# A graph network on one core: VectorE's comparisons placed by the end of GpSimd's gathers, and 21 of 49 one-hots per loop on VectorE

### Which function is being tuned?

```python
# 6250 nodes, 106250 edges, 128 channels, float32
h = relu(layernorm(x))
# layer 0: per edge a message, per node the maximum
feat = concatenate([h[dst], h[src] - h[dst]], axis=-1)
agg = segment_max(feat @ W.T + b, dst)        # = A[dst] + B[src], B from the second half of W
x = x + relu(agg)
# layer 1: per node the sum of its edges' attributes, then three dense layers
agg2 = segment_sum(edge_attr_128, dst)
x = x + mlp(concatenate([relu(layernorm(x)), agg2, u]))
```

### What does the change do?

VectorE puts the comparison of a step ahead of its maximum and sum, and, in the loops that make one-hots, waits first until GpSimd has ended the second gather after the one whose rows the step uses; each gather signals a new semaphore, `gather_issued`, at its end on the engine. VectorE makes three of each period of seven one-hots instead of two, 21 per loop, and ScalarE 28. The buffers stay 14 one-hots in all: ScalarE has two sets of 4, VectorE 6 single ones.

```diff
-BY_ACT, BY_DVE = 5, 2
-DVE_SPLIT = [(0, 4), (4, 8), (8, 11), (11, 14)]
+BY_ACT, BY_DVE = 4, 3
+DVE_SPLIT = [(0, 6), (6, 11), (11, 16), (16, 21)]
...
+        gather_issued = sem("gather_issued")
...
+        def gathers_before(i, s):
+
+            if isinstance(i, int) and i < FIRST:
+                return (i * SLOTS + s) * CHUNK
+            return (i - FIRST) * (SLOTS * CHUNK - ON_PE) + FIRST * SLOTS * CHUNK + s * CHUNK - max(s - 1, 0)
...
                     pool.indirect_dma_start(
                         gat[:, s, j, :], None, B_rows,
-                        bass.IndirectOffsetOnAxis(ap=src_t[:, k0 + j:k0 + j + 1], axis=0)).then_inc(signals[j], 16)
+                        bass.IndirectOffsetOnAxis(ap=src_t[:, k0 + j:k0 + j + 1], axis=0),
+                        engine_sem=gather_issued).then_inc(signals[j], 16)
...
+            def picks(i):
+
+                return since(i, FIRST - 1) and not (isinstance(i, int) and i == LOOPS - 1)
+
             def beside(i, s, q, j):
 
                 if j == 0 and later(i):
                     dve.wait_ge(counted, i * SLOTS + s - (SLOTS - 1))
                 if j in (0, 2):
                     low_bits(i, s, j // 2)
-                elif j == 4:
+                    return
+                if j == 4:
                     high_bits(i, s)
-                elif j < CHUNK - 1 and since(i, FIRST - 1) and not (isinstance(i, int) and i == LOOPS - 1):
+                if picks(i):
                     if s == 0 and j == 1:
                         dve.wait_ge(keys_in, (i - FIRST + 2) * 16)
                         dve.tensor_copy(key_words[1 - q], keys_sb).then_inc(keys_taken, 1)
                         dve.wait_ge(keys_taken, i - FIRST + 2)
                     lo, hi = DVE_SPLIT[s]
-                    m = lo + (j // 2 if j < CHUNK - 2 else 3)
+                    m = lo + max(j - 2, 0)
                     if m < hi:
                         one_hot(i + 1, 1 - q, m)
 
...
                     else:
                         dve.wait_ge(gathered[s][j], i * 16 + 16)
+                        if picks(i):
+                            dve.wait_ge(gather_issued, gathers_before(i, s) + j + 3)
+                    beside(i, s, q, j)
...
                         ins.then_inc(sum_done[s], 1)
-                    beside(i, s, q, j)
```

### What did one profiled run look like?

The page is one execution under the profiler, slowest core; times in us unless marked ns, Lnnn a source line. Parts: engine busy times, 40 slices in busy tenths (PEclk is TensorE's granted clock), DMA queues, the critical chain, the costliest instruction groups (busy, mean ns, idle before and its releaser), DMA issues.

```text
span 1123.9 us, 19852 instructions
## 1 busy us (share of the span) xinstructions
PE 830.5 (74%) x4986; PEld 506.3 (45%) x4990; DVE 778.1 (69%) x2706; ACT 847.6 (75%) x1250; POOL 826.2 (74%) x835
## 2 busy tenths in 40 slices
PE   6237878887686787877877868778768588952587
PEld 6234434544454454544543535445435344531355
DVE  7796667676665876776758757767577477766675
ACT  4258979788699696996987969959969789820375
POOL 5587777777777777777777777777777777775772
PEclk9668999899899898998998989989989899975699
DMA  8866777777687777976877668768776778774353
GB/s 216 218 178 184 211 228 231 218 231 230 209 237 231 227 213 206 260 225 197 248 233 227 205 196 263 228 199 247 232 225 209 211 242 238 213 241 155 94 152 101
DMA packets 87036, 239.09 MB, mean 213 GB/s; under 512 B 20083, under 2 KB 46171, under 8 KB 73756
## 3 DMA queue, kind: packets, MB, share of 16 engines
q1 hardware_dynamic: 60028, 181.51, 50.9%
q0 software_dynamic: 26768, 56.54, 20.5%
q10 hardware_dynamic: 144, 0.13, 0.0%
HBM read 122.44 MB, written 115.68 MB: 212 GB/s over the span
## 4 chain that ended last, share of the span: by engine, by line
POOL 71%; issue 22%; PE 4%; DMA 1%; DVE 1%; ACT 0%; POOLq 0%; DVEq 0%; ACTq 0%
POOL ring L529 67%; POOL ring L558 3%; PE pM L749 1%; PE pT L740 1%; PE pO L891 0%; DMA X<-x_dram 0%; PE pM L869 0%; PE pH L879 0%; DMA ring<-run_rows,end_i 0%; PE pM L870 0%; DMA B_rows<-AB 0%; DVE stats L939 0%; DMA ring<-B_rows,src_t 0%; DMA run_rows<-fix,fix_i 0%; POOLq L526 0%
## 5 line engine op out<-in xcount | busy, mean ns | idle before, releaser
L529 POOL DMA_INDIRECT ring<-B_rows,src_t x760 | 761.9, 1002 | 240.8 <-issue 231.3
L809 PE MATMUL pM<-edges,AB 128*128 128x384 bf16 x2352 | 604.4, 341 | 0.0
L809 PE MATMUL pM<-edges,tiles 128*128 128x384 bf16 x1176 | 404.6, 344 | 191.2 <-DVE edges L1051 131.1
L1113 DVE SCALAR_TENSOR_TENSOR ring<-ring,drop 128x128 f32<-128x128 f32 x760 | 261.6, 344 | 270.6 <-DMA ring<-B_rows,src_t 193.0
L639 ACT ACTIVATE edges<-edges,ones 128x1920 bf16<-128x1920 bf16 x168 | 318.5, 1896 | 5.5
L809 PEld LDWEIGHTS pM<-edges,AB 128*128 128x128 bf16 x2352 | 240.2, 102 | 151.3 <-issue 27.1
L636 ACT ACTIVATE edges<-w_both,tiles 128x384 bf16<-128x384 f32 x420 | 220.8, 601 | 88.6 <-PE pM L809 86.6
L1125 DVE SCALAR_TENSOR_TENSOR ring<-ring,keep 128x128 f32<-128x128 f32 x832 | 286.7, 345 | 0.0
L809 PEld LDWEIGHTS pM<-edges,tiles 128*128 128x128 bf16 x1176 | 120.4, 102 | 321.6 <-DVE edges L1051 161.6
L636 ACT ACTIVATE edges<-names_more,tiles 128x384 bf16<-128x384 f32 x420 | 220.6, 601 | 14.2 <-PE pM L809 11.1
L1051 DVE TENSOR_SCALAR edges<-pT,tiles 128x384 bf16<-128x384 bf16 x336 | 137.8, 410 | 3.4 <-DVE pT L1083 1.5
(11 more groups left out here) (148 smaller groups left out, 375.6 us busy)
## 6 DMA issues: line engine op xcount, KB each, us to landing
run_rows<-ring SPq DMA_DIRECT2D x103, 1024.0 KB, 5.1
ring<-edge_attr_dram SPq DMA_DIRECT2D x104, 448.0 KB
ring<-B_rows,src_t POOLq DMA_INDIRECT x760, 2.6
ring<-edge_attr_dram SPq DMA_DIRECT2D x104, 60.0 KB
X<-x_dram SPq DMA_DIRECT2D x6, 448.0 KB, 6.7
B_rows<-AB SPq DMA_DIRECT2D x6, 448.0 KB, 3.2
names_more<-pe_names SPq DMA_DIRECT2D x12, 192.0 KB
fix<-pe_keys SPq DMA_DIRECT2D x24, 96.0 KB
```

The source lines that it names most:

```text
L529: pool.indirect_dma_start(gat[:, s, j, :], None, B_rows, bass.IndirectOffsetOnAxis(ap=src_t[:, k0 + j:k0 + j + 1], axis=0)).then_inc(signa ...
L809: mm = pe.matmul(pGT[q], B_parts[part][:, t, :], hot, start=(t == 0 and part == 0), stop=(t == NT - 1 and part == 2))
L1113: ins = dve.scalar_tensor_tensor(out=to[:, 0:D], in0=was[:, 0:D], scalar=drop[:, bass.ds(k0 + j, 1)], in1=rows, op0=ALU.add, op1=ALU.max)
```

### How fast was the old version?

| | |
|---|---|
| time, median of 3 (lowest to highest) | 1126.93 us (1124.47 to 1135.19) |
| the profiled execution: time, span | 1125.7 us, 1123.9 us |
| GpSimd busy | 826.2 us, 74% |
| ScalarE busy | 847.6 us, 75% |
| TensorE busy | 830.5 us, 74% |
| VectorE busy | 778.1 us, 69% |
| DMA, mean over the span | 213 GB/s |

### Faster or slower?

New time over old: 1.0044, so close to no change.

| | before | after |
|---|---|---|
| time, median of 12 runs each | 1126.03 us | 1132.03 us |
| ratio, 95% interval | | 1.0044 [1.0023, 1.0065] |
| the profiled execution: time, span | 1125.7, 1123.9 us | 1133.19, 1131.5 us |
| the 760 gathers, busy in all | 761.9 us | 768.6 us |

What follows compares the result with a forecast made beforehand. GpSimd's gathers were taken to bound the kernel while edges are streamed; half of a 47 us ceiling, some 24 us, was put as saved, with nothing for the added signal: 1127 - 24 = 1103 us, range 1080 to 1136.

Steps and rivals of the forecast that it cites:

- the saving of 24 us: Whole kernel: half of the 47 us ceiling put as saved, some 24 us, from 1127 to 1103 us.
- That GpSimd's gathers bound the kernel: While edges are streamed: 760 gathers at 1002 ns, about 0.3 us between them, are the chain's largest link.
- The ceiling of 47 us, if all gathers took 0.94 us: GpSimd's gathers: 760 times 62 ns would go, 47 us at most.
- That the wait would release the steps at a gather's end, so that half the ceiling is saved: VectorE's steps: comparisons should begin in the 0.3 us gap between gathers; half of 47 us, some 24 us, saved.
- That comparisons cost GpSimd time by their place in a gather: Gathers beside VectorE's bf16 comparisons: 1.40 us with one beginning 0.50 us in; not lengthened with one begun 0.10 us before.
- The way to the other side: One-hot loops: landings release most steps, nothing aligned, 33 comparisons instead of 26; 13 us more, 1140 us; slower-by-over-1% chance 0.13.
- the added signal is free: GpSimd's gathers: the signal added to each is priced at nothing; no row shows it.
- ScalarE's relief off the path: One-hot loops: seven comparisons per loop move from ScalarE to VectorE, 2.9 us VectorE has free; ScalarE's relief gains nothing.

Runs made afterwards that it cites:

- the best order tried: Changed kernel with the wait on the sixth gather, 21 one-hots, and 32 of the maximum's 128 channels ahead of the comparison: 1098.26 us, ratio 0.9731.
- two with a part of the change undone: Changed kernel without VectorE's wait on the gathers' ends: 1131.06 us, ratio 1.0029; changed kernel with 14 one-hots instead of 21: 1121.15 us, ratio 0.9949.

### Why was the prediction wrong?

The main cause of the measured outcome: the wait came too early to do anything, so the gathers went on starting while VectorE ran its maxima and sums, and lost slightly more by it than before. In all nine traces a gather of 105 to 1000 us is lengthened by more than 0.021 us only when it starts while VectorE runs a maximum or a sum whose two operands, the running value and the edge's row or attributes, both lie in SBUF. In the kernel before these are 318 of 688 gathers and 37.4 of the 37.9 us of lengthening; in the kernel after 293 of 684 gathers and 43.1 of 43.8 us. Of all 760 gathers 64 took over 1.2 us before and 77 after. With the second operand of maximum and sum taken from a constant tile in PSUM, and nothing else changed in the kernel before (its result then leaves the rows and attributes out), no gather of the loops took over 0.961 us and the time fell to 0.9654 [0.9614, 0.9693] of it. The measured 1132.03 us lies below the 1136 us at which the predicted range ended only because that range reached past no gain at all; the saving of 24 us did not come.

Point by point:

- **That GpSimd's gathers bound the kernel** was right. The chain stayed with them (71%), and 6.7 us more gather time gave 6.0 us more time.
- **The ceiling of 47 us, if all gathers took 0.94 us**, was right in size. The kernel with the PSUM operand came within 10 ns of that per gather and gained 39 us (0.0346 of the 1126.03 us before).
- **That the wait would release the steps at a gather's end, so that half the ceiling is saved**, is the step that failed. I compared the two gathers of the wait, about 2.5 us, with the longest idle wait of VectorE, 3.9 us, and took the second for an exception. Needed was the distance between the end of a gather and the start of the step that uses its rows, and the timelines before had it: a median of 6.30 us, at least 3.10. Late landings set it: a step before which VectorE had idled for over 0.1 us began at least 4.68 us behind its gather (107 steps of the kernel before), and the steps after it follow in order, with GpSimd gathers ahead by then. In the kernel after no step began less than 0.80 us behind the end it waited for, and with the wait taken out alone the ratio was 1.0029 [1.0014, 1.0045], no different. With the wait on the sixth gather instead of the second it did bind: 528 of 710 gathers then started in a comparison, the gathers' mean fell to 965 ns and the ratio to 0.9778 [0.9757, 0.9798]. That is 25 us saved, close to the 24 forecast, but the agreement is luck: the forecast had another wait and another reason.
- **That comparisons cost GpSimd time by their place in a gather** was a wrong reading of two correct rows. The long gather had a comparison inside it, 0.50 us after its start, and I stopped there. The row that mattered stood above it, in the same timeline of the kernel before:

```profile
526.79 0.41 DVE L1051 TENSOR_SCALAR edges<-pT,tiles 128x384 bf16<-128x384 bf16 x1
527.11 0.34 DVE L1113 SCALAR_TENSOR_TENSOR ring<-ring,drop 128x128 f32<-128x128 f32 x1
527.14 1.40 POOL L529 DMA_INDIRECT ring<-B_rows,src_t  x1 [0.30 <-issue]
527.37 0.35 DVE L1125 SCALAR_TENSOR_TENSOR ring<-ring,keep 128x128 f32<-128x128 f32 x1
```

  The gather started 0.03 us after a maximum. A comparison that runs when a gather starts costs it 0.002 us (121 such gathers before, 190 after). Aligned comparisons fill the instant at which a gather starts and keep maximum and sum out of it. They are not needed for it, though: with the late wait and the comparison put back behind maximum and sum the ratio was 0.9752 [0.9730, 0.9774], and there 613 of 708 gathers started in a maximum or sum, but lost only 0.021 us each. 270 of them started 0.05 to 0.10 us after a maximum that the wait had just released, and lost 0.002. So the late wait spares the gathers in either order, by fixing where in VectorE's work they start.
- **The way to the other side, landings releasing most steps and 33 comparisons per loop instead of 26 costing 13 us**, had the right mechanism in its first half, and its sign came true with 6 us. Its price per comparison has no basis: a comparison as such costs GpSimd nothing. That the seven added ones still cost 11 us without a binding wait (0.9949 [0.9930, 0.9968] with 14 one-hots in the new order, 1.0044 with 21) shows in how deep gathers collide: with 14, 41 gathers took over 1.2 us, with 21, 77. Why the one rhythm of steps hits worse than the other I haven't settled. The same holds for the 0.5% that the new order brought with 14 one-hots.
- **That the added signal is free and ScalarE's relief off the path** was right: the idle time between gathers stayed at 240.8 us, and ScalarE's busy time fell from 847.6 to 719.0 us without any gain that shows.

The Trainium skill, page "SBUF — State Buffer", section "SBUF: two separate sides", says that VectorE and GpSimd share one pair of ports under an exclusive lock, that a VectorE instruction with two SBUF inputs takes it against a GpSimd operation that reads SBUF, and that the loser is blocked until the other is through. This case agrees on which instructions collide: two SBUF operands cost a mean of 0.118 us per gather that starts in them, one SBUF and one PSUM operand 0.001. It does not agree on how long the loser is blocked. Gathers that started 0.05 to 0.10 us after a sum of 0.34 us had begun lost 0.114 us on average, about half of what was left of it, and those that started at 0.20 to 0.25 us lost 0.006. And VectorE's rows show no loss to a running gather: in the kernel before, maxima that began inside a gather took 341 ns and those that began between gathers 343.

### What carries over to other kernels?

To align one engine's work with another's, first measure when the waiting engine really starts, step by step, against the event it is to wait for; a wait that is always passed already is no change at all. When an instruction is lengthened, look at what the other engine was running at the instant it started, for every instance in the trace, before blaming what runs in the middle of it. Where VectorE works beside gathers issued by GpSimd, count how many of an instruction's operands lie in SBUF: with one taken from PSUM the kernel took 1086.79 us, against 1098.26 us for the best order tried. That run left the rows and attributes out of the result; what it costs to bring such an operand into PSUM no run here shows.

### What did the runs show of the hardware that I had not expected?

- A gather is sensitive only at its start. In the kernels before and after and in two with a part of the change undone, a gather that started 0.05 to 0.10 us after a sum had begun was lengthened by 0.114 us on average (122 gathers), at 0.10 to 0.15 us by 0.099 (88), at 0.15 to 0.20 us by 0.061 (115), at 0.20 to 0.25 us by 0.006 (64). Under 0.05 us it was anything from 0 to 0.21 (114). This looks like waiting until the sum is some 0.22 us old, an estimate from these figures. Behind a maximum the lengthening reaches 0.47 us, which fits losing to the sum behind it as well. The size of the piece matters too: gathers that started in a maximum over only 32 channels, both operands in SBUF, were lengthened by 0.003 us (144).
- A maximum that a wait has just released is an exception. With the comparison last and the late wait, 270 gathers started 0.05 to 0.10 us after such a maximum and were lengthened by 0.002 us. Its row is 0.40 us long instead of 0.34, and the sum follows 0.32 us after it instead of 0.26, so it may read later than its row says. That is argued, not shown; the 12 gathers of all traces that started 0.10 to 0.20 us after such a maximum did lose 0.081 us on average.
- Gathered rows land well after GpSimd is done with a gather, and some of them very late. Where the trace of the kernel before tells the landing (69 gathers of these loops), 59 landed 1.4 to 2.3 us after the gather's end and 10 at 4.6 to 6.4 us; in the kernel after 68 landed at 1.5 to 2.6 us and 47 at 4.5 to 6.8. No step of these loops, in the kernels before and after and in two with a part of the change undone, began less than 3.0 us after the end of its gather. The wait for the sixth gather on, some 7.5 us after the step's own, lies behind even these late landings; the wait for the second, some 2.6 us after the step's own, lies ahead of them.
